# Row maxima subtracted by GpSimd for one half of each unit in the fourth attention layer

### What is the reference?

```python
scores = einsum('bkgld,bksd->bkgls', q, k) * scale      # 128 queries x 128 keys
scores = scores + encoder_attention_mask[:, :, None, :, :]
attn = softmax(scores, axis=-1)
out = einsum('bkgls,bksd->bkgld', attn, v)
out = out.transpose(0, 3, 1, 2, 4).reshape(b, l, H) @ Wo + bo
x = out + hidden_state
return (x - mu) * rsqrt(var + EPS) * gamma + beta
```

### Which lines change?

In layer four the second half of each unit no longer goes to ScalarE with a bias for each head. GpSimd adds the negated maxima to all four heads in one pass, in place, and ScalarE takes one exponential over 512 columns. The eight passes stand in GpSimd's list behind the two residual additions and ahead of the final norms.

```diff
+SHIFTED = (1,)
...
+        shifted_halves = sem("shifted_halves")
...
                 for half in halves:
+                    if layer == 3 and half in SHIFTED:
+
+                        part = probs[:, n % 4, half * 512:(half + 1) * 512]
+                        act.wait_ge(shifted_halves, (n - number(3, 0, 0)) * len(SHIFTED) + SHIFTED.index(half) + 1)
+                        nc.scalar.activation(part, part, ACT.Exp).then_inc(exp_halves, 1)
+                        continue
                     act.wait_ge(max_halves, 2 * (n - N0) + half + 1)
...
+            def shift(b, u, half):
+
+                n = number(3, b, u)
+                pool.wait_ge(max_halves, 2 * (n - N0) + half + 1)
+                pv = probs[:, n % 4, half * 512:(half + 1) * 512].rearrange("p (h s) -> p h s", h=4)
+                nc.gpsimd.tensor_tensor(pv, pv, negmax[:, n % 4, half * 4:half * 4 + 4].unsqueeze(2).broadcast_to(list(pv.shape)),
+                                        ALU.add).then_inc(shifted_halves, 1)
...
             residual3(1)
             residual3(0)
+            shift(0, 0, 1)
+            shift(0, 1, 1)
+            shift(0, 2, 1)
+            shift(0, 3, 1)
+            shift(1, 0, 1)
+            shift(1, 1, 1)
+            shift(1, 2, 1)
+            shift(1, 3, 1)
             inverse(0, 1, EPS3, var_ready, V4)
             inverse(1, 1, EPS3, var_ready, V4)
```

### Where does the old version spend its time?

How to read it: one execution, slowest core, us unless ns; L and a number is a source line. 1 busy time by engine, 2 the same in 40 slices (tenths; PEclk the granted TensorE clock), 3 DMA queues, 4 the chain that set the end, 5 groups by cost and what they waited for, 6 DMA issues and landing times.

```text
span 229.6 us, 5085 instructions; the slowest of 8 cores (225.8 to 229.6 us)
## 1 busy us (share of the span) xinstructions
PE 212.6 (93%) x1964; PEld 170.9 (74%) x1964; DVE 145.6 (63%) x293; ACT 154.1 (67%) x451; POOL 97.1 (42%) x97
## 2 busy tenths in 40 slices
PE   7749999999999999999999999999888999999961
PEld 3549988898988988987777878985567975556740
DVE  1344867476566854236998962438994417979973
ACT  3355898877978559413899965245796238999940
POOL 7044787696695444223357996322010200200011
PEclk9967999999999999999999999999999999999996
DMA  6985369377640000007940000000000000000000
GB/s 129 235 243 159 100 130 198 116 270 188 227 148 3 0 1 4 0 3 271 283 177 3 0 4 3 1 0 0 3 0 3 0 3 0 0 4 0 4 23 23
DMA packets 5975, 16.99 MB, mean 74 GB/s; under 512 B 832, under 2 KB 2880, under 8 KB 5312
## 3 DMA queue, kind: packets, MB, share of 16 engines
q1 hardware_dynamic: 5952, 16.68, 25.2%
HBM read 16.41 MB, written 0.26 MB: 73 GB/s over the span
## 4 chain that ended last, share of the span: by engine, by line
PE 69%; ACT 14%; DVE 9%; DMA 4%; issue 2%; POOL 1%; POOLq 0%; SPq 0%; DVEq 0%; ACTq 0%
PE ps_w L442 10%; ACT probs L1671 9%; PE ps_t L528 7%; PE ps_t L539 7%; PE ps_w L727 6%; PE ps_s L506 6%; PE ps_w L487 5%; PE ps_w L736 5%; DMA w_raw<-w_dram 4%; ACT pt L1679 4%; PE ps_w L561 3%; PE ps_t L622 3%; DVE probs L1197 2%; PE ps_s L809 2%; DVE negmax L1205 2%; PE ps_s L643 2%
## 5 line engine op out<-in xcount | busy, mean ns | idle before, releaser
L1671 ACT ACTIVATE probs<-probs,negmax 128x128 f32<-128x128 f32 (+1 forms) x128 | 46.1, 422 | 9.8 <-DVE negmax L1205 9.7
L1874 POOL TENSOR_TENSOR probs<-probs,rsum 128x1024 f32<-128x1024 f32 (+1 forms) x16 | 29.4, 1840 | 22.8 <-DVE rsum L1058 20.0
L1610 ACT ACTIVATE probs<-ps_s,negmax 128x256 f32<-128x256 f32 x64 | 29.7, 488 | 1.5 <-DVE negmax L1063 1.4
L1205 DVE TENSOR_REDUCE negmax<-probs 128x4 f32<-128x512 f32 (+1 forms) x40 | 26.6, 677 | 0.6 <-DVE q_m L1255 0.2
L622 PE MATMUL ps_t<-ident,probs 128*128 128x128 f32 x160 | 23.5, 280 | 2.0 <-ACT probs L1671 1.7
L1679 ACT COPY pt<-ps_t 128x512 f32<-128x512 f32 x40 | 22.1, 579 | 3.7 <-PE ps_t L622 3.7
L622 PEld LDWEIGHTS ps_t<-ident,probs 128*128 128x128 f32 x160 | 17.4, 140 | 9.0 <-ACT probs L1671 4.9
L442 PE MATMUL ps_w<-z_hi,w_hi 128*128 128x256 f32 x64 | 20.1, 313 | 4.2 <-DVE q_lo L1023 4.0
L1889 POOL TENSOR_SCALAR var_eps<-mv 128x1 f32<-128x1 f32 (+1 forms) x10 | 2.8, 280 | 44.1 <-DVE mv L1156 42.2
L1053 DVE TENSOR_REDUCE negmax<-ps_s 128x4 f32<-128x1024 f32 x15 | 17.8, 1215 | 4.1 <-PE ps_s L506 4.1
L1881 POOL TENSOR_TENSOR probs<-probs,rsum 128x512 f32<-128x512 f32 x16 | 16.4, 1040 | 9.1 <-DVE rsum L1233 9.1
(11 more groups left out here) (160 smaller groups left out, 520.1 us busy)
## 6 DMA issues: line engine op xcount, KB each, us to landing
m_w<-wm_dram SPq DMA_DIRECT2D x2, 2048.0 KB, 12.7
w_raw<-w_dram SPq DMA_DIRECT2D x7, 512.0 KB, 6.8
wv_raw<-w_dram SPq DMA_DIRECT2D x8, 256.0 KB, 5.0
a_w<-wa_dram SPq DMA_DIRECT2D x2, 1024.0 KB, 6.6
row<-rows_dram SPq DMA_DIRECT2D x1, 1376.0 KB, 10.8
a_w<-wa_dram SPq DMA_DIRECT2D x1, 704.0 KB, 4.3
w_raw<-w_dram SPq DMA_DIRECT2D x2, 256.0 KB, 4.8
wo<-wo_t_dram SPq DMA_DIRECT2D x1, 512.0 KB, 3.2
```

The lines of the kernel that those rows point to most:

```text
L1205: nc.vector.tensor_reduce(negmax[:, n % 4, half * heads:(half + 1) * heads], split_heads(layer, probs[:, n % 4, half * 512:(half + 1) * 51 ...
L1610: ins = nc.scalar.activation(probs[:, slot, j * LEN:(j + 1) * LEN], ps_s[:, n % 2, h, it * LEN:(it + 1) * LEN], ACT.Exp, bias=negmax[:, sl ...
L1671: ins = nc.scalar.activation(part, part, ACT.Exp, bias=negmax[:, n % 4, j:j + 1], scale=1.0, accum_out=psum_row[:, n % 4, j:j + 1] if laye ...
L1874: nc.gpsimd.tensor_tensor(pv, pv, rsum[:, n % 4, first:4].unsqueeze(2).broadcast_to(list(pv.shape)), ALU.mult).then_inc(probs_ready, 1)
```

### How long did it take before?

| what | us |
|---|---|
| median of 3 runs (range) | 231.86 (230.98 to 231.94) |
| profiled execution | 231.42 |
| its span, slowest core | 229.6 |
| PE busy, share of the span | 212.6, 93% |
| ACT busy | 154.1, 67% |
| DVE busy | 145.6, 63% |
| POOL busy | 97.1, 42% |

### What did the forecast say?

VectorE's scaling and row maxima were taken to pace layer four's later units, ScalarE following closely. A delay of 4.0 us less 0.6 regained gave +3.4 us, so 235.3 us, range 233.5 to 237.2.

### Did it help?

Slower: a run takes 2.6% more time than it did.

The changed kernel takes 237.78 us (median of 4 runs, 236.55 to 238.14) beside 231.59 us for the kernel before (4 runs, 230.98 to 231.94). The ratio is 1.0258, with a 95% interval of 1.0227 to 1.029: 6.2 us slower by the medians. The slowest core's span goes from 229.6 to 236.2 us. Each timeline here is that of the slowest core of its run. Up to layer four the two agree within 0.3 us: the first scaling of layer four starts at 190.03 before and at 190.26 after.

A forecast was written before the change was run, and what follows sets the result against it.

The forecast's parts named there:

- The relief: Layer four, eight units: one 512-column exponential (0.57 us) replaces four of 128 (1.28 us), about 5.5 us less ScalarE work.
- 4.0 us of delay: Layer four's start: first pass waits behind residual additions, so the first turned unit's copies start at 201.2, not 197.19.
- 0.6 regained: Layer four: 0.4 us back at its end, last exponential at 218.9 instead of 219.35, and perhaps 0.2 of small gaps.
- A TensorE hole of 3 us: Layer four: TensorE idle 3 us, its transposes delayed; this might lower its granted clock for a while, not priced.

### Why was the prediction wrong?

The forecast was 235.3 us with a range of 233.5 to 237.2, and 237.78 us was measured. The direction was right, and so was the first and larger part of the cause; the second part was named in the forecast and given no price, and the time lies above the range.

- *What bounds the layer.* The forecast said that VectorE, not ScalarE, paces the later units, so ScalarE's saved work gives little back. That held. With the first two passes moved ahead of the residual additions, ScalarE's busy time from 205 to 214 us was 7.18 us instead of 8.63 and the kernel took 231.52 us, ratio 0.9995 to the kernel before. The relief was a little smaller than forecast: ScalarE's busy time fell by 4.7 us, from 154.1 to 149.4, where about 5.5 was forecast (eight times the forecast's own 1.28 less 0.57 is 5.7).
- *The main cause.* The forecast said that the passes stand behind two residual additions in GpSimd's list, that the first of these waits for VectorE's addition at 196.3, and that ScalarE stands still until then. The trace after has that wait, 6.03 us, and the first copies start at 201.29, where 201.2 was forecast. The close match owes a little to chance: layer four begins 0.23 us later in this trace, so the delay proper is 3.9 us and not 4.1. Moving just the first two passes ahead took the kernel from 237.78 to 231.52 us. The reverse holds as well: with a wait for the two residual additions put into the old kernel, and no GpSimd pass, it took 238.43 us, so waiting by itself is enough for a loss of this size.
- *The size without the clock.* The sum was 4.0 us of delay less 0.6 regained, +3.4 us. With TensorE kept busy during its wait, so that its clock stayed at 1.00, the changed kernel took 235.27 us, 3.7 us above the kernel before. This part was sized within 0.3 us; of the 0.6 regained only about 0.2 is seen.
- *The step that failed.* "A TensorE hole of 3 us might also lower its granted clock for a while, which I do not price." The hole was forecast at 3 us and was 3.08; the clock fell to 0.50, and with it came 237.78 - 235.27 = 2.5 us. So a term of 2.5 us stood in the sum at nothing, and the range's upper end, 237.2, left only 1.9 us above the forecast.

The kernel before could have warned of the term, though not given its size. These rows are VectorE's scaling of the fifth unit's scores (start, length, work; idle time ahead of it) in the kernel before, in the changed kernel, and in the changed kernel with TensorE kept busy:

```profile
203.45 1.29 DVE L1197 SCALAR_TENSOR_TENSOR probs<-ps_s,amask 128x512 f32<-128x512 f32 x2 [1.29 <-PE ps_s L809]
...
210.27 1.29 DVE L1199 SCALAR_TENSOR_TENSOR probs<-ps_s,amask 128x512 f32<-128x512 f32 x2 [2.67 <-PE ps_s L811]
...
207.46 1.29 DVE L1202 SCALAR_TENSOR_TENSOR probs<-ps_s,amask 128x512 f32<-128x512 f32 x2 [1.21 <-PE ps_s L811]
```

From the first copies of the layer to this scaling the kernel before takes 203.45 - 197.19 = 6.26 us, and TensorE hardly rests in it, so a lower clock there had to cost something. At half clock the same stretch took 210.27 - 201.29 = 8.98 us, and with the clock held 207.46 - 201.35 = 6.11 us: 2.9 us more, not twice the time. How long the clock would stay low could not be read from the kernel before.

So the cause of the 6.2 us is one queue order: the passes stand behind additions whose input comes late. About 3.7 us are the delay itself, and 2.5 us are TensorE at half clock behind it.

The Trainium skill, "TensorE: Matmul & The Clock Gate", section "HAM oscillation — how this bites in real kernels", says of a kernel in which TensorE waits for DMA that the wait throttles its clock, so that the work behind it starts cold. On the slowest core the trace agrees, for a wait on ScalarE: the clock is 1.00 ahead of the 3.08 us wait and 0.50 behind it, and the eight transposes behind it take 1.97 us. On another core of the same run they took 1.09 us, full speed, and the clock fell only after them, so the work behind a wait does not always start cold.

The Trainium skill, "GPSIMD Engine Reference", section "8. Key points", says that GpSimd shares its SBUF interfaces with VectorE and contends with VectorE instructions that have two SBUF inputs or run in a two-port mode. No run here tests the case of two SBUF inputs: beside the passes VectorE runs only instructions with at most one input from SBUF. Its scaling, one input from PSUM and one from SBUF, has a mean of 686 ns with the passes and 684 without them.

### What carries over to other kernels?

Work given to an engine that looks idle still stands in that engine's list: look at what the instruction ahead of it waits for, not at how busy the engine is. When a forecast opens a hole in TensorE's work, price it twice, once as delay and once for the work behind it at half clock. Single rows took nearly twice their time (1.97 us instead of 1.09), but the whole stretch behind the hole took 9.0 us instead of 6.1. The first remedy is the order: the first two passes ahead of the additions gave all of the loss back. If the waiting can't be avoided, products of no use in it can be cheaper than letting the clock fall: here they gave 2.5 us back.

### What did the runs show of the hardware?

- The clock can fall after TensorE has resumed. In the changed kernel the wait was 3.06 to 3.08 us on every core, yet on two cores the clock was 1.00 through the 4 us of the view that held most of the wait, and fell only in the next 4 us, to means of 0.55 and 0.57. On one of the two the eight transposes behind the wait took 1.09 us, as at full clock. In the old kernel with the added wait, TensorE's first wait was 2.78 or 2.79 us on every core. On the slowest core the transposes behind it ran at full speed (1.09 us for eight), the mean clock from 196 to 200 us was 0.99, a second wait of 1.59 us followed, and the clock was 0.50 from 200 to 208 us; there the second wait may have its part. On two other cores the eight transposes took 1.43 and 1.45 us, with no second wait ahead of them, so there the clock fell while they ran. So a wait that ends at full clock is not yet free of its price.
- The time at half clock differs from core to core behind the same wait: on one core of the changed kernel the clock was 0.72 and 0.85 in the two windows from 196 to 204 us and back to 1.00 in the next, on the slowest one it was 0.76, 0.50, 0.50 and 0.96 from 196 to 212.
- An exponential of 512 columns without a bias took 0.63 us, four of 128 columns 1.28 us, and GpSimd's pass over 512 columns 1.04 us: the pass and the wide exponential, one behind the other, are 0.39 us longer than the four they replace. In the kernel with the first two passes moved ahead this did not show in the time, 231.52 us beside 231.59.
